# First layer: attention operands stacked by batch halves, additions and weight splits on VectorE

### Which function is being tuned?

```python
h = _layernorm(x) * (1 + ca) + sa
sigma_q = elu_plus_one(h @ w_q.T); sigma_k = elu_plus_one(h @ w_k.T); v = h @ w_v.T      # 64 wide
memory_output = (sigma_q @ memory) / clip(sigma_q @ memory_norm)
kv_cumsum = cumsum(sigma_k outer v, axis=1); k_cumsum = cumsum(sigma_k, axis=1)
local_output = (sigma_q . kv_cumsum) / clip(sigma_q . k_cumsum)
g = sigmoid(gate[0])
x = x + ga * ((g * memory_output + (1 - g) * local_output) @ w_o.T)
h = _layernorm(x) * (1 + cb) + sb
top1 = argmax(softmax(h @ gate_w.T))
x = x + gb * (relu(h @ w1[top1] + b1[top1]) @ w2[top1] + b2[top1] + routed bias terms of the other expert
              + relu(h @ sw1 + sb1) @ sw2 + sb2)
...
```

### Which lines change?

In `layer0`, `sq` and `sk`, the running state, the memory table, the combined output `cT` and the gated output weights `wog` each have the batches 0 and 1 on partitions 0 to 63 and the batches 2 and 3 on partitions 64 to 127. Products of 64 rows go in the order of `pair`: first half, second half, first half, second half. The scores of the two halves go to banks 2 and 3 of X. The state update is two products over two batches each (of which the diagonal blocks are used), the transposes of `sk` and `comb` take two batches at once, and the transposes of `sk` come ahead of the scores. The masked products of all batches come ahead of the state products. `scores_a` moves from step 5 to step 6. The addition of the feed-forward's output to x (`result`) and the low parts of eight weight blocks (`low_part`) move from GpSimd to VectorE, at steps 1 and 7. Three small loads are added at the start.

```diff
...
         rw1 = t("rw1", [P, 2, T2, 2, H0], F32R)
         rw2 = t("rw2", [P, 2, HT0, 2, D], F32R)
         wqkT, wvT = t("wqkT", [P, T2, P]), t("wvT", [P, T2, DM])
-        wog, maug = t("wog", [DM, B, D]), t("maug", [DM, DM + 1])
+        wog, maug = t("wog", [P, 2, D]), t("maug", [P, DM + 1])
         coef = t("coef", [P, 2, B])
         mod = t("mod", [P, 2, T2, B])
         b1, rb1 = t("b1", [P, HT0]), t("rb1", [P, 2, HT0])
...
         xnA = t("a_xn", [P, 4 * D])
         xa, hT = xnA[:].rearrange("p (b d) -> p b d", b=B), xnA[:].rearrange("p (t n) -> p t n", t=T2)
         ex, sg = t("a_exp", [P, TOK]), t("a_sigma", [P, TOK])
-        sq, sk = sg[0:DM], ex[0:DM]
+        sq, sk = t("a_sq", [P, 2 * P]), t("a_sk", [P, 2 * P])
         vaug = t("a_v", [P, B, DM + 1])
         am = t("a_scores", [P, TOK + B * DM])
         amask, ktok = am[:, 0:TOK].rearrange("p (b q) -> p b q", b=B), am[:, TOK:].rearrange("p (b d) -> p b d", b=B)
-        state = t("a_state", [DM, B, DM + 1])
+        state = t("a_state", [P, 2, DM + 1])
         rd = t("a_rden", [P, 2, B])
         memn, comb = t("a_mem", [P, B, DM]), t("a_comb", [P, B, DM])
-        cT = t("a_combT", [DM, TOK])
+        cT = t("a_combT", [P, 2 * P])
 
 
         hB = t("b_h", [P, B, D])
...
         block = s.enter_context(nc.Block())
 
         bs = [slice(b * P, (b + 1) * P) for b in range(B)]
-        aug = [slice(b * (DM + 1), (b + 1) * (DM + 1)) for b in range(B)]
         dm = [slice(b * DM, (b + 1) * DM) for b in range(B)]
         X2 = X[:, 0:2].rearrange("p a n -> p (a n)")
+        half = [slice(h * DM, (h + 1) * DM) for h in range(2)]
+        pair = [(0, 0), (1, 0), (0, 1), (1, 1)]
+        hj = lambda ap_: ap_.rearrange("p (h j d) -> p h j d", h=2, j=2)
         bd = lambda ap_: ap_.rearrange("p (b d) -> p b d", b=B)
         A1 = DM + 1
-        ST0 = B * A1
+        LOC, ST0 = 2 * A1, 4 * A1
         RANK = 400
         TURNS = range(-1, NC)
         isA, isB, isF = (lambda c: 0 <= c < NC), (lambda c: 0 <= c < NC), (lambda c: 0 <= c < NC)
...
                 for b in range(B):
                     pool.indirect_dma_start(dram["ffn_rows"], bass.IndirectOffsetOnAxis(slots[:, c, b:b + 1], 0), hB[:, b, :], None,
                                             bounds_check=S0 - 1, oob_is_err=False).then_inc(sent, 16)
-
-            def result(c):
-                pool.wait_ge(rv, c + 1)
-                pool.tensor_tensor(x[:, :, c, 0:D], x[:, :, c, 0:D], tmp[:], ALU.add).then_inc(rp, 1)
 
             pool.memset(k["mhalf"][:], -0.5).then_inc(sp_, 1)
             pool.memset(ident[:], 0.0).then_inc(sp_, 1)
...
                         pool.wait_ge(endv, EV(0, "zero"))
                         pool.indirect_dma_start(dram["ffn_rows"], bass.IndirectOffsetOnAxis(zslot[:, 0:1], 0), zrow, None,
                                                 bounds_check=S0 - 1, oob_is_err=False).then_inc(zsent, 16)
-                if 0 <= c < 4:
-                    low_part(4 + 2 * c)
-                if isF(c - 1):
-                    result(c - 1)
                 if isB(c + 1):
                     pow_b(c + 1)
                 if isA(c + 3):
                     pow_a(c + 3)
-                if 0 <= c < 4:
-                    low_part(5 + 2 * c)
-            result(NC - 1)
             pool.wait_ge(sent, 16 * NT)
             pool.wait_ge(zsent, 16)
 
...
                 (vrows[24:32], a["L0_c"].rearrange("b (t p) -> (b t) p", p=P)),
                 (vrows[32:40], a["L1_c"].rearrange("b (t p) -> (b t) p", p=P)),
                 (qk_raw[0:DM, :], a["L0_attn_w_q"]), (qk_raw[DM:P, :], a["L0_attn_w_k"]), (v_raw, a["L0_attn_w_v"]),
-                (o_raw, a["L0_attn_w_o"].rearrange("(t p) m -> p t m", p=P)),
-                (maug[:, 0:DM], a["L0_attn_memory"]),
-                (maug[:, DM:DM + 1], a["L0_attn_memory_norm"].rearrange("(p o) -> p o", o=1)),
+                (o_raw[:, :, 0:DM], a["L0_attn_w_o"].rearrange("(t p) m -> p t m", p=P)),
+                (o_raw[:, :, DM:P], a["L0_attn_w_o"].rearrange("(t p) m -> p t m", p=P)),
+                (maug[0:DM, 0:DM], a["L0_attn_memory"]),
+                (maug[DM:P, 0:DM], a["L0_attn_memory"]),
+                (maug[0:DM, DM:DM + 1], a["L0_attn_memory_norm"].rearrange("(p o) -> p o", o=1)),
+                (maug[DM:P, DM:DM + 1], a["L0_attn_memory_norm"].rearrange("(p o) -> p o", o=1)),
                 (mn, a["L0_attn_memory_norm"].partition_broadcast(P)),
                 (gcol[:], a["L0_attn_gate"].partition_broadcast(P)),
                 (gwrows, a["L0_ffn_gate_w"].rearrange("e d -> (e d)").partition_broadcast(P).rearrange("p (e d) -> p e d", e=2)),
...
 
             def sigma(c):
                 v.wait_ge(aa, AA(c, "exp"))
-                v.tensor_tensor(sq, ex[0:DM], sg[0:DM], ALU.add).then_inc(av, 1)
-                v.wait_ge(av, AV(c, "sigq"))
-                v.tensor_tensor(sk, ex[DM:P], sg[DM:P], ALU.add).then_inc(av, 1)
+                reach(v, at, AT(c - 1, "state"))
+                for dst, part, name in ((sq, half[0], "sigq"), (sk, half[1], "sigk")):
+                    for h in range(2):
+                        cols = slice(h * 2 * P, (h + 1) * 2 * P)
+                        ins = v.tensor_tensor(dst[half[h]], ex[part, cols], sg[part, cols], ALU.add)
+                    ins.then_inc(av, 1)
 
             def scores(c):
                 v.wait_ge(at, AT(c, "scores"))
                 reach(v, at, AT(c - 1, "state"))
                 if c == 0:
                     v.wait_ge(sp_, G(0, "causal"))
-                v.tensor_tensor(amask, X[:, 3].rearrange("p (b q) -> p b q", b=B), causal.unsqueeze(1).to_broadcast([P, B, P]), ALU.mult).then_inc(av, 1)
-                v.wait_ge(at, AT(c, "kT"))
+                for h in range(2):
+                    ins = v.tensor_tensor(amask[:, 2 * h:2 * h + 2], X[:, 2 + h, 0:2 * P].rearrange("p (j q) -> p j q", j=2),
+                                          causal.unsqueeze(1).to_broadcast([P, 2, P]), ALU.mult)
+                ins.then_inc(av, 1)
                 v.tensor_copy(ktok, X[:, 2, B * DM:2 * B * DM].rearrange("p (b d) -> p b d", b=B)).then_inc(av, 1)
 
             def combine(c):
                 v.wait_ge(at, AT(c, "state"))
                 reach(v, bt, BT(c - 1, "rank"))
                 v.wait_ge(sv, SV(0, "state"))
-                n3 = 3 * A1
-                v.tensor_scalar(rd[:, 0, :], mem[:, :, DM], MEM_EPS, None, ALU.max)
-                v.tensor_scalar(rd[:, 1, :], loc[:, :, DM], MEM_EPS, None, ALU.max).then_inc(av, 1)
-                v.tensor_tensor(state[:, 0:3], state[:, 0:3], X[0:DM, 2, ST0:ST0 + n3].rearrange("p (b d) -> p b d", b=3), ALU.add).then_inc(av, 1)
-                v.tensor_tensor(state[:, 3], state[:, 3], X[0:DM, 3, ST0:ST0 + A1], ALU.add).then_inc(av, 1)
+                v.tensor_scalar(per_row(0), mem[:, :, :, DM], MEM_EPS, None, ALU.max)
+                v.tensor_scalar(per_row(1), loc[:, :, :, DM], MEM_EPS, None, ALU.max).then_inc(av, 1)
+                for h, name in ((0, "state"), (1, "stateb")):
+                    own = X[half[h], 2:4, ST0 + 0:ST0 + LOC][:, :, h * A1:(h + 1) * A1]
+                    v.tensor_tensor(state[half[h]], state[half[h]], own, ALU.add).then_inc(av, 1)
                 v.wait_ge(av, AV(c, "den"))
                 v.reciprocal(rd[:], rd[:]).then_inc(av, 1)
                 v.wait_ge(av, AV(c, "recip"))
...
                 v.wait_ge(av, AV(c, "coef"))
                 if c == 0:
                     v.wait_ge(sp_, G(0, "causal"))
-                v.tensor_tensor(memn[:], mem[:, :, 0:DM], rd[:, 0, :].unsqueeze(2).to_broadcast([P, B, DM]), ALU.mult).then_inc(av, 1)
+                wide = lambda i: per_row(i).unsqueeze(3).to_broadcast([P, 2, 2, DM])
+                by_half = lambda ap_: ap_.rearrange("p (j h) d -> p h j d", h=2)
+                v.tensor_tensor(by_half(memn[:]), mem[:, :, :, 0:DM], wide(0), ALU.mult).then_inc(av, 1)
                 reach(v, bt, BT(c - 1, "combT"))
-                v.tensor_tensor(comb[:], loc[:, :, 0:DM], rd[:, 1, :].unsqueeze(2).to_broadcast([P, B, DM]), ALU.mult).then_inc(av, 1)
+                v.tensor_tensor(by_half(comb[:]), loc[:, :, :, 0:DM], wide(1), ALU.mult).then_inc(av, 1)
                 v.wait_ge(av, AV(c, "loc"))
                 v.tensor_tensor(comb[:], comb[:], memn[:], ALU.add).then_inc(av, 1)
 
...
 
             def result(c):
                 v.wait_ge(downs, step(c, HT0 - 1))
-                reach(v, rp, c)
                 if c == 0:
                     v.wait_ge(sv, SV(0, "gb"))
                 v.tensor_tensor(tmp[:], bd(Y[:, 2:4].rearrange("p a n -> p (a n)")), gbrow[:], ALU.mult).then_inc(rv, 1)
+                v.wait_ge(rv, c + 1)
+                v.tensor_tensor(x[:, :, c, 0:D], x[:, :, c, 0:D], tmp[:], ALU.add).then_inc(rp, 1)
+
+            def low_part(i):
+                v.wait_ge(high, i + 1)
+                v.tensor_tensor(parts[i][2], raw(i), parts[i][1].bitcast(F32), ALU.subtract).then_inc(low_w, 1)
 
```

(69 more changed lines are left out.)

### Where does the old version spend its time?

One profiled execution on the slowest core, in us unless ns is written; L12 is line 12 of the kernel. 1 busy time (PEld: TensorE's weight loads), 2 busy tenths in 40 slices (PEclk: granted clock), 3 DMA queues, 4 the chain that ended last, 5 costly groups with the idle time before them and its releaser, 6 DMA issues. The chain is left out here.

```text
span 1376.3 us, 21014 instructions
## 1 busy us (share of the span) xinstructions
PE 1190.9 (87%) x7207; PEld 1052.6 (76%) x7208; DVE 827.5 (60%) x1719; ACT 550.7 (40%) x1012; POOL 541.8 (39%) x396
## 2 busy tenths in 40 slices
PE   4879999999999999973677887855999799999995
PEld 3668888888988888862566776644887799999995
DVE  1455776654545555545667888865555466666662
ACT  3335565453412211112254344423443455555552
POOL 2222334222200000006664324220566378888886
PEclk9869999999999999995887899966999899999998
DMA  7101110101109961113111000005454657666662
GB/s 261 31 18 37 39 47 17 47 16 28 35 20 161 168 103 39 39 45 109 32 31 47 16 15 25 22 16 170 162 176 146 169 148 174 164 165 158 148 118 39
DMA packets 107260, 116.99 MB, mean 85 GB/s; under 512 B 12574, under 2 KB 98046, under 8 KB 107058
## 3 DMA queue, kind: packets, MB, share of 16 engines
q1 hardware_dynamic: 63954, 70.94, 16.9%
q0 software_dynamic: 21552, 33.91, 11.1%
q10 hardware_dynamic: 21680, 11.16, 6.1%
HBM read 69.29 MB, written 46.55 MB: 84 GB/s over the span
## 5 line engine op out<-in xcount | busy, mean ns | idle before, releaser
L2277 POOL DMA_INDIRECT out<-expert_out,ew_idx x80 | 138.5, 1732 | 34.4 <-issue 20.7
L1318 POOL DMA_INDIRECT gathered<-ffn_out,slots x32 | 36.1, 1128 | 239.1 <-POOLq L251 227.6
L243 PE MATMUL X<-expert_hin,ew_h 128*128 128x320 f32 (+1 forms) x384 | 120.6, 314 | 2.4 <-DVE expert_hin L1880 1.7
L244 PE MATMUL X<-expert_hin,ew_h 128*128 128x320 f32 (+1 forms) x384 | 119.5, 311 | 0.0
L245 PE MATMUL X<-expert_hin,ew_l 128*128 128x320 f32 (+1 forms) x384 | 119.5, 311 | 0.0
L2286 POOL DMA_INDIRECT ew_gains<-batch_gates,ew_batch x80 | 92.2, 1153 | 43.9 <-issue 23.5
L652 ACT ACTIVATE f_parts<-X 128x512 fp32r<-128x512 f32 x66 | 35.9, 595 | 180.6 <-PE X L1156 180.6
L801 DVE TENSOR_TENSOR f_parts<-f_hid,f_parts 128x512 fp32r<-128x512 f32 x64 | 56.9, 890 | 75.4 <-ACT f_parts L572 75.3
L1148 PE MATMUL Y<-rw,f_hS 128*128 (+1 forms) x396 | 102.1, 408 | 0.0
L1166 PE MATMUL X<-rw,f_parts 128*128 (+1 forms) x264 | 94.8, 398 | 1.5 <-DVE f_parts L911 1.5
L2028 POOL DMA_INDIRECT expert_rows<-x,slot x64 | 66.6, 1041 | 56.1 <-DVE x L2138 36.4
(11 more groups left out here) (399 smaller groups left out, 3527.0 us busy)
## 6 DMA issues: line engine op xcount, KB each, us to landing
expert_rows<-a_mem ACTq DMA_DIRECT2D x1, 10320.0 KB, 85.9
ew_rows<-expert_rows SPq DMA_DIRECT2D x16, 645.0 KB, 4.5
ew_raw<-in_L_ffn_w_gate SPq DMA_DIRECT2D x16, 352.0 KB, 5.3
ew_raw<-in_L_ffn_w_up SPq DMA_DIRECT2D x16, 352.0 KB, 6.1
a_xn<-ffn_rows SPq DMA_DIRECT2D x33, 128.0 KB, 2.2
ffn_out<-f_hid SPq DMA_DIRECT2D x33, 128.0 KB, 1.7
staging<-in_L_ffn_w SPq DMA_DIRECT2D x8, 512.0 KB, 3.6
x_residual<-c_x SPq DMA_DIRECT2D x8, 512.0 KB, 2.9
```

What stands on the lines that cost most here:

```text
L243: pe.matmul(out, wh, xh, start=start, stop=False)
L244: pe.matmul(out, wh, xl, start=False, stop=False)
L2277: pool.indirect_dma_start(dram["out"], bass.IndirectOffsetOnAxis(idx[:, un.q, j:j + 1], 0), sw.out[:, un.q, j, :], None, compute_op=ALU.ad ...
```

### What were the times without the change?

| | |
|---|---|
| median of three runs | 1383.61 us |
| the profiled execution's own time | 1377.99 us |
| its span | 1376.3 us |
| its mean granted TensorE clock | 0.914 |
| busy TensorE / VectorE / ScalarE / GpSimd | 1190.9 / 827.5 / 550.7 / 541.8 us |

### Did it help?

The edit saved 3.3% of the run time.

The kernel after took 1337.16 us (median of four runs, 1335.73 to 1341.01), the kernel before 1383.46 in the same comparison: a ratio of 0.9672, 95% interval 0.9653 to 0.9691, so by this ratio 45 us less (43 to 48).

What follows compares the result with a forecast made beforehand. TensorE was taken to set the first layer's time; 27 us removed (work and waits) less 3 us added on VectorE gave 24 us of 1383.6, so 1359 us, range 1342 to 1377.

Steps and rivals of the forecast that it cites:

- The bound: First layer's eight turns: TensorE is busy nearly without a gap and sets the time, so what leaves its order leaves the time.
- the clock: Behind the value block, clock 0.54 for 6.2 us, about 3 us lost; denser block may shorten or move dips: plus or minus 6.
- the 24 of the sum: Whole kernel: 27 us removed less 3 us added gives 24 us saved of 1383.6.
- The work: TensorE's attention in the first layer: 16 us from the two row halves running at once, 5 from state updates and small transposes.
- output projection: 64-row attention matmul, 18.1 us: loses some 8 us if the two row halves run at once.
- scores: 64-row attention matmul, 9.0 us: loses 3 us if the two row halves run at once.
- memory products: 64-row attention matmul, 9.7 us: loses 2 us if the two row halves run at once.
- masked and state products: Alternating attention products whose busy times cover each other: together lose 3 us if the row halves run at once.
- state updates and small transposes: Attention: updates drop from four products to two, 8.1 to about 5 us, and small transposes halve in number: together 5 us.
- VectorE: Takes eight additions and eight weight splits, 19 us in all, ahead of its part in the hidden tiles: 3 us charged.
- Waits: TensorE's attention: scores a step later remove 3.9 us on VectorE; of the projection's 8.6 on ScalarE perhaps 2 goes.

### Why was the forecast too small?

**The bound was right.** TensorE sets the first layer's time, and what left its order left the end: its first product of the routed experts comes 43.1 us earlier, and the span of the profiled execution ended 42.3 us earlier (the medians differ by 45).

**The term that failed: the clock.** The forecast said that a denser block "may shorten such dips, or move them: plus or minus 6", and put nothing in the sum. It was the second largest term. Up to the routed experts, TensorE's busy time had lost 31.0 us to stretches at 1.2 GHz, and after the change 10.0; 15 of the 21 us lie in the seven turns between the first and the last scatter of rows (GpSimd scatters them once in each turn). The trace before had the size of it: five turns out of seven had a mean granted clock of 0.87 to 0.96, while the forecast worked out the loss of one dip alone, about 3 us, and never added up the others. Without the clock the traces save 22.1 us, near the 24 of the sum, but by errors that cancel: more work saved, no wait saved, and a later start.

**The main cause is TensorE's attention block**, which gives work and clock together. With only the masked and state products put back in turn, the rest as after, the kernel took 1351.48 us for 1334.84 to 1337.16 with them grouped: in the traces 8.5 us of work and 10.6 of clock. (By the medians, 16.6 us on the same chip, some 8 are left for the clock.) With only those products grouped and all else as before, the work fell by 7.5 us while the clock's loss was still 28.6 us, 12 us faster in all. Neither the grouping nor the rest of the change alone kept the clock up in every turn: between the first and the last scatter of rows the loss was 15.4 us before, 13.7 with the grouping alone, 8.5 with all but the grouping, and 0.2 with both. In order of the length of the value block (the memory, masked, state and update products of a turn) at the full clock, the losses up to the routed experts were 31.0 us at 4.56 us (before), 20.6 at 4.06 (stacked, in turn), 28.6 at 3.71 (grouped, not stacked), and 10.0 at 2.77 (after). So this block's length alone doesn't order them. The projection, which stacking also shortens by 0.85 us a turn, the transposes and the scores' move by one step weren't varied by themselves. Which of them has the rest of the clock's gain stays open.

**The work: 21 us forecast, 25 measured.** The total is near for a poor reason: one term was missed by 7 us one way, and another by 2.5 the other. By one turn at the full clock, times eight (which adds up to 25.8; over the whole stretch it is 25.1):

| | forecast | measured |
|---|---|---|
| output projection, 1.92 to 1.07 us | 8 | 6.8 |
| scores, 0.99 to 0.65 | 3 | 2.7 |
| memory products, 1.03 to 0.59 | 2 | 3.5 |
| masked and state products, 2.92 to 1.63 | 3 | 10.3 |
| state updates and small transposes | 5 | 2.5 |

That the two halves of the rows run beside each other was right, at almost a factor of two, for the 65-column products too. The masked and state products were the missed size. Before, the four masked and four state products stood in turn, with eight changes between 128-row and 64-row products up to the state updates, and grouping leaves two. At a change the next instruction starts 0.20 us after the last and the one behind it another 0.16, in place of 0.112 each. Six changes fewer at 0.14 us are 0.85 us a turn, or 7 us of the 10.3, and the kernel before with the grouping alone shows them (7.5 us less work). The other 3.4 are the state products side by side, about the 3 forecast. The forecast put no price on the new order, although the change lists all masked products ahead of the state products. The Trainium skill, page "TensorEngine Tiling (Array Packing)", section "Key Properties", says that changing the tiling mode, not just the tile, drains TensorE; the trace agrees that a change costs time, with 0.14 us at each.

**VectorE: 3 us of cost forecast, 6 of gain measured.** It was right that VectorE has room. Wrong was that moving the additions and weight splits there would cost TensorE 3 us. With them back on GpSimd and the rest as after, the kernel took 1340.42 us, against 1334.84 with them on VectorE and only the listed order of the halves changed. TensorE's idle time rose from 16.7 to 21.2 us by one wait for VectorE (5.8 us for 0.7). In the kernel before that wait was nil, so there the move had none of it to remove: it kept the shorter block from gaining a new wait. With the move alone the kernel before still became faster, 1374.06 us for 1380.46, and no trace shows by what. VectorE's total busy time grew by only 10.3 us (827.5 to 837.8) although sixteen operations of 1.2 us were added. Its own 128x512 subtractions went from 890 to 687 ns in the mean, with the longest at 3798 ns before and 695 after. Before, ten of the 64 took over 750 ns, and each of the ten overlapped a 128x1024 operation of GpSimd; after, none did. The longest began at 178.18 us, while GpSimd's two ran from 177.07 to 181.42, and ended 0.56 us behind them. The Trainium skill, page "SBUF — State Buffer", section "SBUF: two separate sides", calls the port pair of VectorE and GpSimd an exclusive lock that a VectorE operation with two SBUF inputs also contends for against a GpSimd operation that reads SBUF; the 3798 ns beside GpSimd's two operations agree with that.

**Waits: 6 us of gain forecast, 0.4 of loss measured, VectorE's part included.** TensorE's idle time behind its first product was 16.3 us before and 16.7 after. The wait for the scores' operands (3.9 us) came back at the transposes that now stand ahead of the scores (3.1); the projection's wait for its copied operand went only from 8.6 to 7.5; the wait at the memory products rose from 2.6 to 4.1. And one cost was not in the sum: TensorE's first product starts at 19.2 us for 16.7, behind a load that is now the last of sixteen small ones in place of thirteen.

### What carries over to other kernels?

Add up the granted clock of every turn, not of one: here the turns lost 15 us to half rate beside the 14 us that the value block itself could be shortened by, and nearly all of it went only when the block was both stacked and grouped. Put small-contraction products on both halves of the rows, and group them by row count (0.14 us for each change here); the order of the halves needed no arranging. When GpSimd and VectorE share elementwise work in SBUF, count the slowing of VectorE's own operations before you call GpSimd's time free.

### What did the runs show of the hardware?

Instructions of 64 rows on the two halves ran in pairs, 7 ns apart, and also (14 ns) when all of the first half were listed first: two of 480 ns within 0.49 us. The Trainium skill, page "TensorE: Matmul & The Clock Gate", section "The mechanism", has matmuls start strictly in program order. Here the listed order and the measured pairs don't fit that. Each product is two instructions on the same half, and instructions of one half started at least 0.21 us apart where all lay on one half, so the partner that starts 14 ns behind the first must be one of the other half, listed later. That reading is inferred, since the records don't name the half. It fits that the gap grew from 7 to 14 ns when the partner stood twice as far down the list. The pairs themselves are measured, and the measurement decides.

Eight products that alternate between 128 and 64 rows took 2.92 us, and grouped on one half of the rows 2.06 (200.03 to 202.10 in the kernel with the grouping alone). The six changes fewer come to 0.14 us each.
